# The first experts' sigmoid: pairs of blocks, with half of the reciprocals as exp(-ln) on ScalarE

**Profiler page.** The page is one execution under the profiler, slowest core; times in us unless marked ns, Lnnn a source line. Parts: engine busy times, 40 slices in busy tenths (PEclk is TensorE's granted clock), DMA queues, the critical chain, the costliest instruction groups (busy, mean ns, idle before and its releaser), DMA issues. The chain is left out here.

```text
span 508.8 us, 8174 instructions
## 1 busy us (share of the span) xinstructions
PE 428.2 (84%) x2827; PEld 345.4 (68%) x2827; DVE 329.5 (65%) x778; ACT 248.3 (49%) x542; POOL 135.2 (27%) x138
## 2 busy tenths in 40 slices
PE   3675998958699998899888999778897669999996
PEld 1342443537489777798777997667897557778875
DVE  2888377554988449996569984587422155555895
ACT  1024676535378555596473885351443244444332
POOL 6634000003401137011162020533247730000640
PEclk9997999798889999999999999899987979999999
DMA  7995300045000000000000000113032522221230
GB/s 199 307 357 80 44 0 1 0 127 168 1 1 1 2 2 0 1 2 1 1 1 1 1 2 0 48 50 91 3 102 105 177 73 83 86 73 53 82 106 21
DMA packets 27768, 31.19 MB, mean 61 GB/s; under 512 B 5104, under 2 KB 25120, under 8 KB 27472
## 3 DMA queue, kind: packets, MB, share of 16 engines
q1 hardware_dynamic: 23328, 23.92, 15.0%
q0 software_dynamic: 4400, 6.75, 5.9%
HBM read 25.68 MB, written 7.60 MB: 65 GB/s over the span
## 5 line engine op out<-in xcount | busy, mean ns | idle before, releaser
L1647 DVE RECIPROCAL egh<-egh 128x256 bf16<-128x256 bf16 x44 | 76.7, 1743 | 7.4 <-ACT egh L842 7.4
L1285 PE MATMUL bank<-kv,probs 128*128 128x65 f32 x512 | 64.8, 271 | 2.0 <-DVE ctxn L1755 1.9
L1285 PEld LDWEIGHTS bank<-kv,probs 128*128 128x128 f32 x512 | 63.1, 193 | 2.8 <-ACT probs L922 1.7
L922 ACT ACTIVATE probs<-bank 128x512 f32<-128x512 f32 x64 | 37.4, 589 | 26.7 <-PE bank L1268 26.0
L1728 DVE TENSOR_REDUCE negm<-bank 128x2 f32<-128x512 f32 x64 | 41.3, 686 | 3.2 <-PE bank L1242 2.9
L838 ACT ACTIVATE gu_all<-bank 128x512 bf16<-128x512 f32 x44 | 26.1, 593 | 32.8 <-PE bank L1080 32.8
L1242 PE MATMUL bank<-Kh,Qs 128*128 128x256 f32 x128 | 31.5, 335 | 12.5 <-DVE negm L1728 6.1
L1264 PE MATMUL bank<-Qs,Kh 128*128 128x256 f32 x128 | 41.8, 327 | 0.0
L665 POOL TENSOR_SCALAR veps<-mv 128x2 f32<-128x2 f32 x12 | 2.7, 225 | 143.0 <-DVE mv L1479 143.0
L1268 PE MATMUL bank<-negmT,sel 128*128 128x256 f32 x128 | 36.8, 288 | 3.6 <-ACT negmT L912 3.6
L676 POOL TENSOR_TENSOR W<-w_in,W 128x512 fp32r<-128x512 f32 x24 | 30.0, 1280 | 31.8 <-issue 28.1
(11 more groups left out here) (212 smaller groups left out, 957.0 us busy)
## 6 DMA issues: line engine op xcount, KB each, us to landing
xs<-f3A SPq DMA_DIRECT2D x1, 2432.0 KB, 9.7
xin<-xs SPq DMA_DIRECT2D x19, 128.0 KB, 2.1
ys<-y SPq DMA_DIRECT2D x19, 128.0 KB, 2.0
w_q<-in_wq SPq DMA_DIRECT2D x2, 1024.0 KB, 13.5
w_o<-in_woT SPq DMA_DIRECT2D x1, 2048.0 KB, 11.6
w_in<-in_L_ffn_Wg SPq DMA_DIRECT2D x8, 256.0 KB, 3.2
w_in<-in_L_ffn_Wu SPq DMA_DIRECT2D x8, 256.0 KB, 2.8
w_in<-in_L_ffn_Wd SPq DMA_DIRECT2D x8, 256.0 KB, 3.1
```

The costliest lines, as they stand in the source:

```text
L922: done(act.activation(flat(pT[:, n % 3]), bank1(b, FILL_ST + h)[:], ACT.Exp), "p_ready")
L1285: ins = pe.matmul(bank_v(b, h // 2)[:, at:at + DC + 1], pT[:, n % 3, lt, t * P:(t + 1) * P], kv[:, b * T + lt], start=(lt == 0), stop=(lt ...
L1647: done(dve.reciprocal(eg[:, j], eg[:, j]), "e1")
```

**Starting point.**

| what | before |
|---|---|
| three runs | 510.74, 513.63 and 690.82 us |
| the profiled execution | 510.64 us, its span 508.8 us |
| busy over the span: TensorE, VectorE, ScalarE | 428.2, 329.5, 248.3 us |
| busy from 60 to 100 us: TensorE, VectorE, ScalarE | 37.05, 26.27, 27.97 of 40 us |
| from 140 to 180 us | 37.78, 29.34, 27.54 of 40 us |
| from 260 to 300 us | 35.98, 37.96, 27.72 of 40 us |

**Task.**

```python
xb = flat.astype(jnp.bfloat16)
ge = jnp.einsum('nh,eih->nei', xb, wg)      # bfloat16
ue = jnp.einsum('nh,eih->nei', xb, wu)
he = jax.nn.sigmoid(ge) * ue                # rounded to bfloat16 at each step
de = jnp.einsum('nei,ehi->neh', he, wd)
routed = (comb.astype(jnp.bfloat16)[:, :, None] * de).astype(jnp.float32).sum(axis=1)
```

**Modification.** The blocks are taken in pairs (five pairs and a single last block, numbered 0 to 5). exp(-gate) is one ScalarE instruction for a pair; adding 1, with a cap at the largest bfloat16, moves to VectorE. For pairs 1, 3 and 5 VectorE takes the reciprocal; for pairs 0, 2 and 4 ScalarE takes ln(2^-64 z) and then exp(-ln - 64 ln 2). The product with up is one VectorE instruction for a pair and is listed two pairs later. Two semaphores, eg_ln and eg_inv, are new.

```diff
@@ -23,12 +23,19 @@
 NE = 8
 I0 = 176
 J0 = NE * I0 // P
+PAIRS = [(j, min(j + 2, J0)) for j in range(0, J0, 2)]
 NH = 16
 NP = NH // 2
 KD, CQ, R = 128, 192, 64
 I1 = 256
 IC = I1 // P
 LIMIT = 7.0
+
+
+SHIFT = 64
+
+BY_LN = [p for p in range(len(PAIRS)) if p % 2 == 0]
+BF16_MAX = float(2.0 ** 128 - 2.0 ** 120)
 EPS = 1e-5
 MASKED = -1.0e38
 
@@ -185,6 +192,7 @@
         ident_b = sb("ident_b", [P, P], BF16)
         sel = sb("sel", [P, NH * P], F32R)
         neg_half = sb("neg_half", [P, B * T])
+        shift_back = sb("shift_back", [P, 1])
         gates = sb("gates", [P, 4])
         tgate = sb("tgate", [P, 4])
         tgate_half = sb("tgate_half", [P, 1])
...
@@ -641,6 +649,7 @@
             load(pool, mask_s, d["mask_s"].rearrange("(t p) k -> p t k", p=P), "mask")
             load(pool, mask_k.rearrange("p b k -> p (b k)"), d["mask_k"].to_broadcast([P, B * S]), "mask")
             done(pool.memset(neg_half[:], -0.5), "neg_half_set")
+            done(pool.memset(shift_back[:], -SHIFT * float(np.log(2.0))), "neg_half_set")
             loaded(pool, "mask")
             done(pool.tensor_scalar(mask_sf[:], mask_s, MASKED, None, ALU.mult), "mask_f")
             done(pool.tensor_scalar(mask_kf, mask_k, MASKED, None, ALU.mult), "mask_f")
@@ -831,16 +840,33 @@
                     act.wait_ge(S_["s0_ready"], B)
                     act.wait_ge(S_["mask_f"], 2)
                     own(act, "act_const")
+                    act.wait_ge(S_["neg_half_set"], 2)
+                    act.wait_ge(S_["x1_ready"], B)
                 if b >= 1:
-                    act.wait_ge(S_["he_ready"], J0 * b)
+                    act.wait_ge(S_["he_ready"], len(PAIRS) * b)
+
+                def inverse(p):
+
+                    lo, hi = PAIRS[p]
+                    act.wait_ge(S_["eg_ready"], len(PAIRS) * b + p + 1)
+                    if "eg_inv" in cnt:
+                        own(act, "eg_inv")
+                    done(act.activation(flat(ex[:, p % 2, 0:hi - lo]), flat(eg[:, lo:hi]), ACT.Ln, scale=2.0 ** -SHIFT), "eg_ln")
+                    own(act, "eg_ln")
+                    done(act.activation(flat(eg[:, lo:hi]), flat(ex[:, p % 2, 0:hi - lo]), ACT.Exp, bias=shift_back[:], scale=-1.0), "eg_inv")
+
                 for j in range(J0):
                     act.wait_ge(S_["gu_ready"], b * J0 + j + 1)
                     done(act.activation(flat(gu[:, j]), bank0(b, j)[:], ACT.Copy), "gu_sb")
-                    own(act, "gu_sb")
-                    done(act.activation(eg[:, j], gu[:, j, 0, :], ACT.Exp, scale=-1.0), "eg_exp")
-                    own(act, "eg_exp")
-                    done(act.activation(eg[:, j], eg[:, j], ACT.Copy, bias=1.0), "eg_ready")
-                    yield
+                    p, (lo, hi) = j // 2, PAIRS[j // 2]
+                    if j == hi - 1:
+                        own(act, "gu_sb")
+                        done(act.activation(eg[:, lo:hi], gu[:, lo:hi, 0, :], ACT.Exp, scale=-1.0), "eg_exp")
+                        if p - 1 in BY_LN:
+                            inverse(p - 1)
+                    yield
+                if len(PAIRS) - 1 in BY_LN:
+                    inverse(len(PAIRS) - 1)
                 yield
                 for n in range(8):
                     m = 8 * b + n
@@ -1099,7 +1125,7 @@
                 loaded(pe, "wd0")
                 pe.wait_ge(S_["act_const"], 4)
                 pe.wait_ge(S_["hsT_sb"], 2 * (b + 1))
-                pe.wait_ge(S_["he_ready"], J0 * (b + 1))
+                pe.wait_ge(S_["he_ready"], len(PAIRS) * (b + 1))
                 for n in range(8):
                     t, q = n // 4, n % 4
                     bk = wait_fill0(pe, b, J0 + n)
@@ -1637,23 +1663,32 @@
                 router([bank[(3, 0)[t]][:, 2 * I0:SG] for t in range(T)], b)
                 yield
                 yield
-                def weigh_up(j):
-                    done(dve.tensor_tensor(he[:, j], eg[:, j], gu[:, j, 1, :], ALU.mult), "he_ready")
+                def weigh_up(p):
+                    lo, hi = PAIRS[p]
+                    if p in BY_LN:
+                        dve.wait_ge(S_["eg_inv"], len(BY_LN) * b + BY_LN.index(p) + 1)
+                    else:
+                        dve.wait_ge(S_["e1"], cnt["e1"])
+                    if b and p == 0:
+                        dve.wait_ge(S_["d_ready"], NE * b)
+                    done(dve.tensor_tensor(he[:, lo:hi], eg[:, lo:hi], gu[:, lo:hi, 1, :], ALU.mult), "he_ready")
 
                 yield
                 for j in range(J0):
-                    dve.wait_ge(S_["eg_ready"], J0 * b + j + 1)
-                    with nc.allow_low_precision(reason="the reference rounds each step of this sigmoid to bfloat16"):
-                        done(dve.reciprocal(eg[:, j], eg[:, j]), "e1")
-                    if b and j == 0:
-                        dve.wait_ge(S_["d_ready"], NE * b)
-                    if j:
-                        dve.wait_ge(S_["e1"], cnt["e1"] - 1)
-                        weigh_up(j - 1)
+                    p, (lo, hi) = j // 2, PAIRS[j // 2]
+                    if j == hi - 1:
+                        dve.wait_ge(S_["eg_exp"], len(PAIRS) * b + p + 1)
+                        done(dve.tensor_scalar(eg[:, lo:hi], eg[:, lo:hi], 1.0, BF16_MAX, ALU.add, ALU.min), "eg_ready")
+                        if p >= 2:
+                            weigh_up(p - 2)
+                        if p not in BY_LN:
+                            own(dve, "eg_ready")
+                            with nc.allow_low_precision(reason="the reference rounds each step of this sigmoid to bfloat16"):
+                                done(dve.reciprocal(eg[:, lo:hi], eg[:, lo:hi]), "e1")
                     if j < J0 - 1:
                         yield
-                own(dve, "e1")
-                weigh_up(J0 - 1)
+                weigh_up(len(PAIRS) - 2)
+                weigh_up(len(PAIRS) - 1)
                 yield
                 for n in range(8):
                     yield
```

More of the change, by code:

```diff
@@ L389, in flamingo @@
                   "s0_masked max0 exp0 attn0_step x1_ready x2_ready x3_ready half_set w1_hi w1_lo "
-                  "fT0_ready fT2_ready fT3_ready fT0_sb f2_hi f2_lo q_full cT_full fT3_sb fTb_ready su_ready gu_ready gu_sb eg_exp eg_ready e1 he_ready "
+                  "fT0_ready fT2_ready fT3_ready fT0_sb f2_hi f2_lo q_full cT_full fT3_sb fTb_ready su_ready gu_ready gu_sb eg_exp eg_ready eg_ln eg_inv e1 he_ready "
                   "router_step router_sb router_exp th_ready hs_ready hsT_ready hsT_sb "
```

**Outcome.** Run time went up by 8.1%.

The changed kernel takes 553.16 us (548.41 to 557.97 in ten runs) where the kernel before takes 511.1 us: a ratio of 1.081, 95% interval 1.077 to 1.085. It is slower by 42 us. One of the ten runs of the kernel before took 690.82 us; the ratios leave out such slower executions and compare the others.

What follows compares the result with a forecast made beforehand. TensorE was taken to set most of the pace, held up by VectorE's reciprocals in two places of sequences 1 to 3. A gain of 11 us less 5 for tables, net about 6 us, gave 507 us, 80% range 496 to 523.

Steps and rivals of the forecast that it cites:

- how many loads there are: On ScalarE: two table loads in each of four sequences, 8 x 1.283 = 10 us, half of it showing, 5 us.
- the 11: Expected gain in us: about 3 for each of three sequences beside the row maxima and 0.7 at each end.
- a rival with the right mechanism: ScalarE, 12 inversions: separate exp and ln tables, two loads each, 31 us, mostly exposed, 524 us; slower by over 2%: 0.19.
- The gain beside the row maxima: Sequences 1 to 3: two reciprocals less ahead of VectorE's reductions, where TensorE waits 1.70 us; about 3 us gained each.
- the 0.7 us that TensorE waits behind the last block: End of sequences 1 to 3: TensorE's wait of 0.70 us for he, counted as gained at each end.
- Bursts on ScalarE: ScalarE's own work falls in bursts: up to two more instructions stand ahead of an attention exp.
- The estimate of 0.63 us: ScalarE's 24 added instructions over pairs: 0.417 us plus 256 more elements, 0.63 us each, 15 us in all.
- Adding 1: Moved from ScalarE to VectorE: gives VectorE perhaps 9 us back against 41.8 us of reciprocals removed.
- ScalarE's own work: Loses 18.3 us of adding 1 and about 4 by pairing exp, gains 15: falls by some 7 us.

**Why the prediction was wrong.**

Forecast were 507 us, no change by more than 2% as the likeliest, and 496 to 523 us as the range; it came to 553 us. The main cause is the 24 loads of ScalarE's function table, two in each of twelve inversions: with the logarithm replaced by exp, so that no table is ever switched and every other instruction stays, the kernel took 510.45 us, 0.990 of the kernel before, where the changed kernel stands at 1.081. The loads are worth 0.0905 of 511 us, 46 us. That run's values are not the sigmoid's, but the whole computation with 8 added loads in place of 24, at 516.39 us, says the same.

- **The step that failed: how many loads there are.** The sum took 5 us of the 11 off again for the tables: two loads in each of four sequences, 8 x 1.283 = 10 us, and half of that shown. No run shows this count for the program as it was built; its trace has 24 added loads, 30.8 us. One load stands ahead of every logarithm and one ahead of the exp behind it, although a table with both exists: loaded by hand ahead of a sequence's first logarithm, it served all three inversions and the attention's exp, and the kernel took 516.39 us (ratio 1.006). Four of that run's eight loads stand by hand ahead of tanh; whether tanh needs them no run shows. A table that would serve is not yet the table that is loaded; from the trace of before, with one load in 508.8 us, nothing could be told on it. What came was named as a rival with the right mechanism, separate loads for exp and ln, and given 524 us, as the less likely way.
- **The second step: what a load costs.** In that rival 31 us of loads less 11 us of gain, with a part hidden, made 524 us; measured were 553 us. At a granted clock of 1.00 one load in the stretch of sequence 2 or 3 added 1.4 us, against its own 1.28, and three added 2.9 us, against their own 3.85. Six added 8.3 us in sequence 3 at a clock of 0.96 and 12.7 us in sequence 2 at 0.85. TensorE waited as long in both (7.26 and 7.23 us), and the 4.4 us between them are its own products at the lower clock. Over the blocks of all four sequences TensorE waits 18.6 us longer than before and its own products take 20.5 us longer; the sum had this second part at nothing. Behind a wait of 2.69 us for ScalarE in sequence 2 the granted clock stood at 0.50 from 241 to 250 us, and 41 products ran in that time; behind a wait of 2.70 us at the same place in sequence 3 it stayed at 1.00, and 81 ran in nine microseconds. So the price of the lower clock is shown. That the waits bring it down is not: it fell behind one of two equal waits, and the clock was not changed alone.
- **The gain beside the row maxima was right in kind and over-sized.** 3 us were expected for each of three sequences; from its first block to the copy of the transposed row maxima sequence 3 took 11.65 us before and 9.59 us after, 2.1 us less. Of the 0.7 us that TensorE waits behind the last block little came: without loads 0.5 us of the wait stay, and the time from that copy to the down products is 22.6 us, as before. The sum also put sequence 0 at nothing. Without loads its blocks took 41.93 us where they took 38.94 before; TensorE's wait for the folded weights grew from 2.0 to 4.4 us. In place of 11 us the whole kernel without loads gained 1%, 3 us by its median and 5 by the ratio. The 5 us allowed for 8 loads were not far off: with them the kernel took 516.39 us, 6 us more than with none (8 by the ratios). So even with the 8 loads of the sum the kernel took 516 us and not 507.
- **Bursts on ScalarE were harmless, pairs on VectorE were not.** Without loads two more instructions of 0.6 to 0.7 us ahead of the attention's exp left sequences 2 and 3 at 32.20 us, shorter than before (34.2). That pairing itself costs something was not in the sum: with pairs, the adding of 1 on VectorE and every reciprocal there (3.35 us for a pair) the kernel took 529.07 us, 2.8% more than before. Most of what moving half of the reciprocals gains (3.8%) pays for that, and 1% is left.
- **The sizes of the instructions were right.** The estimate of 0.63 us for an instruction over a pair measured 0.63 us for the logarithm and 0.72 us for the exp behind it, which reads f32 and takes its bias from a tile; which of the two the 0.09 us go with, if either, no run shows. Adding 1 cost VectorE 6.7 us, where 9 were allowed, the author's estimate. Apart from the loads ScalarE's own work fell by 7.8 us, where 7 were expected.

**What to carry to other kernels.**

A new function on ScalarE is costed first by its table: look where the load instructions will stand, in the order of the list, before counting what the function saves; two functions that alternate cost two loads of 1.28 us for each turn where each has a load ahead of it, as here 24 in twelve inversions. A load is short but stands in order, so in a stretch where another engine waits for ScalarE most of it shows (here about 1 us of waiting for a load of 1.28 us), and a lower clock of the waiting engine can double the price: 20.5 us of slower products came on top of 18.6 us of waiting. When a table that has both functions exists, load it by hand for the stretch, and load the other one again where nothing waits (ahead of tanh the time between two sequences stayed at 34.1 us): here that brought the kernel from 1.081 to 1.006 of the time before, which is still no gain.

**What the runs showed of the hardware.**

- A table load took 1.283 us with a gap of no more than 0.02 us on either side: in the kernel after, the exp ahead of it ended at 315.78, the load ran from 315.80 to 317.08, and the logarithm began at 317.10.
- The cost of loads was not proportional to their number: in the changed kernel one in each inversion, 12, cost 13 us, and two in each, 24, cost 46 us. The waits did go with the number (the second twelve added 12.2 us of waiting in the four sequences); what came on top were 17.7 us by which TensorE's own products took longer at a lower granted clock. In the kernel of before, 24 loads cost 27 us, and at a clock of 1.00 six of them 3.7 us in a sequence, less than half of their own 7.7 us.
- VectorE's reciprocal of bfloat16 went with the number of elements (1.74 us for 256 in each partition, 3.35 us for 512), while adding 1 with a cap took 0.29 us for 512: merging two reciprocals saves 0.14 us of 3.49 and doubles the time for which the list is blocked.
